# Ranks of own rows in PSUM, and one ScalarE activation for a root and its reciprocal, in a recommender kernel

## Chip, cores and metric

One core of one Trainium2 chip. The metric is the device time of one execution in microseconds (us); lower is better. The kernel before takes 754.7 us, the median of 3 runs (753.03 to 755.13).

## What is computed

2048 examples; each has one item, one user and 100 history users. The users are rows of a table of 62500 x 128, the items of one of 12500 x 128. An index beyond the end of its table gives the table's last row.

```python
items_emb = item_table[items]
user_emb = user_table[users]
hist_emb = user_table[history_users]                       # 2048 x 100 x 128
scores = jnp.einsum('bhd,bd->bh', hist_emb, user_emb)
user_his_emb = jnp.einsum('bh,bhd->bd', scores, hist_emb)
x = jnp.concatenate([items_emb, user_his_emb, user_emb], axis=1)
x = _dice(_batchnorm(x @ W1 + b1, g1, be1), a1)            # 384 -> 1024
x = _dice(_batchnorm(x @ W2 + b2, g2, be2), a2)            # 1024 -> 512
return x @ W3 + b3
```

`_batchnorm` takes mean and variance over the 2048 examples and divides by `sqrt(var + 1e-5)`. `_dice` takes, for each example, the mean over the features and `var = sum((x - avg)**2 + 0.001)`, then `ps = sigmoid((x - avg) / sqrt(var))` and `ps * x + (1 - ps) * alpha * x`. So there are two roots over features (8 and 4 values to a partition) and two over examples.

## The kernel before

**The gather stream.** Most history indices point at the last row, so the kernel sorts examples by how many do, cuts them into 16 tiles of 128, and fetches only the other rows. GpSimd (POOL) issues them one by one: each is one indirect DMA of 128 rows of the user table (`gather`, L525) into a ring of 16 slots, `rows`, in groups of four. Ahead of a group GpSimd waits for `idx_ready` (VectorE has written the group's indices, L854) and for `rows_free` (ScalarE has read the slots' old rows, L1253). After the third gather of each group it relays to VectorE that the group before has landed (`arrived`, L532).

VectorE handles a group in `weigh`: the product of four slots with the user's row, which lies in PSUM (L839), a sum over 128 (L845), a mask (L849), and the copy of the next indices (L854). ScalarE scales the four slots by the scores (L1253), and TensorE sums the scaled rows into PSUM (L1528). In between, VectorE sorts the next tile's keys eight at a time (L751, L755, L760). While the stream runs, TensorE also does layer 1 of the tile before (L1499, L1508), and VectorE its statistics (L832).

**Placing rows.** A matmul with 0/1 matrices moves the examples' rows to their sorted places. VectorE makes these matrices in two ways, both as one SCALAR_TENSOR_TENSOR that compares a rank, broadcast over 128 columns, with `col_no`, which lies in SBUF. For histories it is `find_places` (L716), whose ranks `rank` lie in PSUM bank 0. For the users' and items' own rows it is `find_own_places`, twice for each tile: five ranks at once (L724, 640 elements), then a loop over what is left, here one pass (L729, 128 elements). Its ranks `own_rank` lie in SBUF and are written twice, at the start, by L743:

```python
nc.vector.tensor_reduce(own_rank[:, i, :], by_slot, AX_X, ALU.add).then_inc(own_ranked, 1)        # L743
nc.vector.scalar_tensor_tensor(own_places[i], own_rank[:, i, 0:OWN_SLOTS].unsqueeze(2).to_broadcast(shape),
                               -float(t * P), col_no[:, 0:P].unsqueeze(1).to_broadcast(shape), ...)  # L724
```

In a tile the two calls stand behind `weigh` of the first and of the second group (in the order of VectorE's instructions), so near the start of the tile.

**Layer 1's batch norm.** ScalarE loads the table of Sqrt ahead with an activation on a dummy (L1306). VectorE makes the variance of the 8 blocks (up to L993), ScalarE takes the root (L1312, `bn_s`), VectorE the reciprocal (L995, `bn_r`), the scale and the shift (L997 to L1001). Meanwhile TensorE runs 40 filler matmuls (`keep_busy`, L1488). Then ScalarE (L1318), VectorE (L1005) and GpSimd (L561) normalise.

**Dice of layer 1 and layer 2, in 9 chunks** c of examples: two of 128, then seven of 256. For a chunk TensorE sums the features (`average`, L1619 and L1627), VectorE subtracts (`center`, L1013), ScalarE squares (L1338, L1341), VectorE halves the squares to `sq_sum` (L1023, L1026, L1029), TensorE sums them over partitions (`variance`, L1635), ScalarE takes the root (`take_root`, L1326), VectorE the reciprocal (`invert`, L1051) into PSUM, VectorE multiplies (`scale`, L1060), ScalarE takes the sigmoid (`open_gate`, L1348), VectorE mixes (`mix`, L1069), and TensorE multiplies with W2 (`product`, L1604). TensorE's order from chunk 2 on: `product(c, 0)`, `variance(c + 1)`, `product(c, 1)`, the average for c + 2, `product(c, 2)`, `product(c, 3)`. ScalarE loads a table ahead of each root and another ahead of each sigmoid.

**The end.** Layer 2's batch norm is again root (L1382), reciprocal (L1117), scale and shift. Then TensorE transposes tiles to examples-in-partitions (L1681, L1688, L1699), VectorE counts statistics (L1133, L1137). For the first eight tiles ScalarE takes the root (L1397), VectorE the reciprocal (L1165) and the argument (L1146); for the other eight GpSimd takes the inverse root by Newton steps (L586 to L599). ScalarE takes the sigmoid (L1402), VectorE sums (L1152), TensorE moves results home (L1708).

Of the kernel before, what the change touches and what calls it, by code (L numbers as in the profile page):

```python
# [6 lines left out]
P = 128  # L7
# [24 lines left out]
CHUNK = 256  # L32
# [6 lines left out]
def recommender_kernel(nc, items, users, history, item_table, user_table, W1, b1, g1, be1, a1,  # L39
# [33 lines left out]
    with ExitStack() as ctx:  # L73
# [69 lines left out]
        own_rank = sb("own_rank", [P, 2, TILES])  # L143
# [57 lines left out]
        bn_s = sb("bn_s", [P, M1])  # L201
# [10 lines left out]
        root = [sb(f"root{i}", [P, CHUNK]) for i in range(2)]  # L212
# [3 lines left out]
        root2 = sb("root2", [P, TILES])  # L216
# [22 lines left out]
        rank = ps[:, 0, 2 * P:2 * P + TILES]  # L239
        rank_bins = ps[:, 1, 144:144 + TILES]  # L240
# [112 lines left out]
        inverted = sem("inverted")  # L353
# [109 lines left out]
        def _(pool):  # L463
# [118 lines left out]
            def invert_root(of):  # L582
# [14 lines left out]
                pool.wait_ge(inv2_step, 2)  # L597
# [26 lines left out]
        def _(dve):  # L624
# [370 lines left out]
            nc.vector.reciprocal(bn_r[:, :], bn_s[:, :]).then_inc(bn_step[0], 1)  # L995
            dve.wait_ge(bn_step[0], n + 6)
            nc.vector.tensor_tensor(scale1[:, :], bn_r[:, :], g1c, ALU.mult).then_inc(bn_step[0], 1)  # L997
            dve.wait_ge(bn_step[0], n + 7)
            nc.vector.tensor_tensor(bn_m[:, :], bn_m[:, :], scale1[:, :], ALU.mult).then_inc(bn_step[0], 1)
            dve.wait_ge(bn_step[0], n + 8)  # L1000
# [52 lines left out]
            def scale(c):  # L1053
# [26 lines left out]
            invert(0)  # L1080
# [5 lines left out]
            invert(1)  # L1086
# [4 lines left out]
            invert(2)  # L1091
# [3 lines left out]
            for c in range(3, N_SPANS):  # L1095
# [6 lines left out]
                invert(c)  # L1102
# [14 lines left out]
            nc.vector.reciprocal(bn_r[:, 0:M2], bn_s[:, 0:M2]).then_inc(bn_step[1], 1)  # L1117
            dve.wait_ge(bn_step[1], M2 + 1)
            nc.vector.tensor_tensor(scale2[:, :], bn_r[:, 0:M2], g2c, ALU.mult).then_inc(bn_step[1], 1)
            dve.wait_ge(bn_step[1], M2 + 2)  # L1120
            nc.vector.tensor_tensor(bn_m[:, 0:M2], mv[:, 0:M2, 0], scale2[:, :], ALU.mult).then_inc(bn_step[1], 1)
            dve.wait_ge(bn_step[1], M2 + 3)
# [16 lines left out]
            def spread(of):  # L1139
                dve.wait_ge(bn_step[1], M2 + 3 + of.stop)  # L1140
# [3 lines left out]
            def make_args(of, before):  # L1144
                dve.wait_ge(inv2_step, before)
# [36 lines left out]
        def _(act):  # L1182
# [123 lines left out]
            nc.scalar.activation(root_dry[:, :], ones[:, 0:1], ACT.Sqrt)  # L1306
# [5 lines left out]
            nc.scalar.activation(bn_s[:, :], bn_v[:, :], ACT.Sqrt, bias=bn_eps[:, 0:1], scale=2.0 / TILES).then_inc(bn_rooted[0], 1)  # L1312
# [69 lines left out]
            nc.scalar.activation(bn_s[:, 0:M2], mv[:, 0:M2, 1], ACT.Sqrt, bias=bn_eps[:, 0:1]).then_inc(bn_rooted[1], 1)  # L1382
# [14 lines left out]
            nc.scalar.activation(root2[:, 0:EARLY], var2[:, 0:EARLY], ACT.Sqrt).then_inc(rooted2, 1)  # L1397
# [365 lines left out]
```

## Time and profile before

| | |
|---|---|
| median of 3 runs | 754.7 us |
| the profiled execution's own time | 753.7 us |
| its span, first to last instruction | 751.9 us |
| around the span | 1.8 us |
| mean granted TensorE clock | 0.842 of full |
| gathers of the stream (L525) | 432, from 24.94 to 574.28 us |
| batch norm 1 and first chunks | about 580 to 619 us |
| steady chunks | 619 to 717 us |
| batch norm 2 and the end | 717 to 752 us |

All durations come from this one execution. A row of a timeline gives start and duration in us, the engine, the line, the operation, output and inputs; the bracket says how long the engine sat idle before it and what ended that. PE is the matmul side of TensorE, PEld its weight load, DVE VectorE, ACT ScalarE, POOL GpSimd.

### The profile page before, as it was taken

Reading aid. Unit: us, or ns where it says so; the run is one execution under the profiler, and the core shown is the slowest. Engines: PE = TensorE matmul, PEld = TensorE weight load, DVE = VectorE, ACT = ScalarE, POOL = GpSimd, SP = SyncE. Lnnn points to the kernel's source line nnn. Section 1 sums busy time; section 2 is a strip of 40 time slices with the busy share of each in tenths; the row PEclk is TensorE's granted clock in tenths of the full one; section 3 lists DMA queues with packets and bytes.
Section 4 is the critical chain, followed back from the end, with each engine's and each line's share of the span. In section 5 each row is a group of like instructions: output and inputs, shape, how many; then the busy total and the mean of one; then the engine's idle time right before and its main releaser. Section 6 shows DMA issues by size and latency. Waiting matters only on the chain.

```text
span 751.9 us, 13818 instructions
## 1 busy us (share of the span) xinstructions
PE 569.9 (76%) x3161; PEld 456.3 (61%) x3161; DVE 513.3 (68%) x1339; ACT 343.8 (46%) x879; POOL 495.2 (66%) x580
## 2 busy tenths in 40 slices
PE   4565677576767775859676875867848989999988
PEld 4553455355545563637454663755628988888878
DVE  8684847384746575665848567575575799998477
ACT  4032344234424252524343543434426778785276
POOL 7677777777777777777777777777774525800064
PEclk9777687768776887778695978879869999999999
DMA  6323122222222212221122222222221000000000
GB/s 205 116 53 55 50 55 53 53 53 54 54 53 51 54 51 53 54 53 50 50 54 52 52 52 53 51 53 53 52 54 34 1 1 2 0 1 1 0 1 1
DMA packets 17229, 34.51 MB, mean 46 GB/s; under 512 B 8104, under 2 KB 8400, under 8 KB 17168
## 3 DMA queue, kind: packets, MB, share of 16 engines
q0 software_dynamic: 14208, 29.13, 15.7%
q1 hardware_dynamic: 2960, 4.67, 1.9%
q8 instruction: 26, 0.43, 0.2%
q14 instruction: 35, 0.29, 0.1%
HBM read 33.76 MB, written 0.01 MB: 45 GB/s over the span
## 4 chain that ended last, share of the span: by engine, by line
PE 30%; issue 27%; DMA 14%; POOL 11%; DVE 10%; ACT 4%; DVEq 1%; ACTq 1%; POOLq 1%
DMA rows<-in_L_rec_user_table_dram,slot_idx 14%; PE ps L1604 13%; POOL rows L525 11%; PE ps L1439 3%; PE ps L1528 3%; ACT scaled L1253 2%; DVE prod L839 2%; DVE work L845 1%; PE ps L1619 1%; PE ps L1418 1%; PE ps L1541 1%; PE ps L1688 1%; ACTq L1253 1%; PE ps L1699 1%; PE ps L1508 1%
## 5 line engine op out<-in xcount | busy, mean ns | idle before, releaser
L525 POOL DMA_INDIRECT rows<-in_L_rec_user_table_dram,slot_idx x432 | 416.0, 963 | 135.4 <-issue 107.9
L1528 PE MATMUL ps<-scaled,ident 128*128 (+1 forms) x204 | 135.3, 752 | 126.3 <-ACT scaled L1253 126.3
L1253 ACT ACTIVATE scaled<-rows,work (+1 forms) x408 | 130.8, 398 | 137.3 <-DVE work L849 126.3
L839 DVE TENSOR_TENSOR prod<-rows,ps 128x512 f32<-128x512 f32 x122 | 83.5, 685 | 146.5 <-POOLq L532 140.7
L1528 PEld LDWEIGHTS ps<-scaled,ident 128*128 128x128 f32 x204 | 36.5, 224 | 167.4 <-issue 157.6
L1604 PE MATMUL ps<-h,w 128*128 128x256 f32 (+1 forms) x576 | 113.3, 356 | 1.0 <-DVE h L1069 1.0
L1604 PEld LDWEIGHTS ps<-h,w 128*128 128x128 f32 x576 | 99.6, 191 | 12.7 <-issue 1.2
L845 DVE TENSOR_REDUCE work<-prod 128x512 f32 (+1 forms) x122 | 83.6, 686 | 9.7
L1439 PEld LDWEIGHTS ps<-wide,h 128*128 128x128 f32 x512 | 73.0, 223 | 12.2 <-issue 12.2
L1439 PE MATMUL ps<-wide,h 128*128 128x104 f32 x512 | 72.5, 304 | 0.0
L1499 PEld LDWEIGHTS ps<-both_T,w 128*128 128x128 f32 x512 | 62.0, 192 | 13.9 <-issue 13.9
L1499 PE MATMUL ps<-both_T,w 128*128 128x128 f32 x512 | 62.4, 275 | 0.0
L561 POOL TENSOR_SCALAR h<-h,scale,shift 128x256 f32<-128x256 f32 (+1 forms) x29 | 22.1, 775 | 38.8 <-DVE h L1069 28.9
L716 DVE SCALAR_TENSOR_TENSOR h<-ps,col_no 128x1024 f32<-128x1024 f32 (+1 forms) x34 | 39.1, 1159 | 8.2 <-ACT ranked L1216 6.1
L579 POOL TENSOR_SCALAR wide<-wide,scale,shift 128x512 f32<-128x512 f32 x1 | 0.9, 912 | 66.2 <-DVE shift L1123 66.2
L1541 PE MATMUL ps<-end_rows,ident 128*128 128x512 f32 x30 | 23.3, 869 | 27.9 <-ACT end_rows L1269 27.9
L1287 ACT ACTIVATE both_T<-ps 128x384 f32<-128x384 f32 (+1 forms) x16 | 7.7, 484 | 72.7 <-PE ps L1564 68.6
L1235 ACT ACTIVATE h<-ps,par 128x128 f32<-128x128 f32 x128 | 36.4, 375 | 9.7 <-PE ps L1508 8.9
L1216 ACT ACTIVATE ranked<-ps 128x104 f32<-128x104 f32 x16 | 4.1, 257 | 78.6 <-PE ps L1439 78.6
L849 DVE SCALAR_TENSOR_TENSOR work<-wide,ends_f,work (+1 forms) x122 | 27.3, 224 | 16.8 <-DVE work L845 11.5
L1455 PE MATMUL ps<-wide 128*128 128x128 f32 x160 | 27.4, 310 | 4.7 <-DVE wide L724 4.7
L1508 PE MATMUL ps<-both_T,w 128*128 128x128 f32 x240 | 29.4, 276 | 0.6 <-ACT both_T L1287 0.6
(234 smaller groups left out, 936.2 us busy)
## 6 DMA issues: line engine op xcount, KB each, us to landing
rows<-in_L_rec_user_table_dram,slot_idx POOLq DMA_INDIRECT x432, 2.5
w<-in_L_rec_W_dram SPq DMA_DIRECT2D x1, 2048.0 KB, 16.2
w<-in_L_rec_W_dram SPq DMA_DIRECT2D x1, 1536.0 KB, 8.2
h<-in_r_history_users_dram SPq DMA_DIRECT2D x2, 400.0 KB, 3.4
wide<-in_L_rec_user_table_dram,own_idx POOLq DMA_INDIRECT x5, 6.3
wide<-in_L_rec_item_table_dram,own_idx POOLq DMA_INDIRECT x5, 6.5
last_row<-in_L_rec_user_table_dram SPq DMA_DIRECT2D x1, 64.0 KB
last_item<-in_L_rec_item_table_dram SPq DMA_DIRECT2D x1, 64.0 KB
```

Of the source, the lines that this page charges most:

```text
L525: nc.gpsimd.indirect_dma_start(rows[:, s, :], None, user_table, bass.IndirectOffsetOnAxis(slot_idx[:, s:s + 1], 0)).then_inc(landed[s], 16)
L716: nc.vector.scalar_tensor_tensor(places[:, of, j, :], rank.rearrange("p (m j) -> p m j", j=2)[:, of, j].unsqueeze(2).to_broadcast(shape), ...
L839: nc.vector.tensor_tensor(prod[:, :, :], rows[:, at, :], user_now.unsqueeze(1).to_broadcast([P, GROUP, D]), ALU.mult).then_inc(multiplied, 1)
L845: nc.vector.tensor_reduce(raw[:, pair], prod[:, :, :], AX_X, ALU.add).then_inc(dotted, 1)
L1235: nc.scalar.activation(h1[:, m, t * P:(t + 1) * P], l1_ps[:, m, :], ACT.Identity, bias=b1c[:, m:m + 1]).then_inc(l1_kept, 1)
L1253: sc = nc.scalar.activation(to, rows_flat[:, bass.ds(at + j * D, D)], ACT.Copy, scale=score[:, bass.ds(pair + j, 1)])
L1439: mm = nc.tensor.matmul(rows_ps, places[:, m, j, :], people[:, 2 * m + j, :], start=(j == 0 and m == 0), stop=(j == 1 and m == M1 - 1), sk ...
L1499: nc.tensor.matmul(l1_ps[:, m, :], w1[:, k, m * P:(m + 1) * P], both_T[:, of:of + P], start=(k == 0 and m == blocks.start), stop=False, sk ...
L1508: mm = nc.tensor.matmul(l1_ps[:, m, :], w1[:, 1, m * P:(m + 1) * P], pooled_T[:, :] if t == TILES - 1 else both_T[:, 2 * P:3 * P], start=F ...
L1528: mm = nc.tensor.matmul(ps[:, 1, :], ident[:, :], scaled[:, bass.ds(at, GROUP * D)], start=first, stop=False, skip_group_check=True)
L1541: mm = nc.tensor.matmul(quarter_ps, ident[:, :], end_rows[:, :, :], start=False, stop=False, skip_group_check=True)
L1604: mm = nc.tensor.matmul(l2_ps[c % 2][:, o, 0:w], w2[:, k, o * P:(o + 1) * P], h1[:, k, chunk(c)], start=(k == 0), stop=(k == M1 - 1))
```

## The change

`own_rank` becomes a view of PSUM bank 0, columns 288 to 320, beside `rank` at columns 256 to 272. Every pair of Sqrt on ScalarE and reciprocal on VectorE becomes one activation, Abs_reciprocal_sqrt, with the same scale and bias, whose output is where the reciprocal wrote: in SBUF for both batch norms and for the first eight tiles at the end, in PSUM bank 5 for the chunks. Semaphore counts follow. GpSimd's Newton steps stay.

```diff
-        own_rank = sb("own_rank", [P, 2, TILES])
-        bn_s = sb("bn_s", [P, M1])
-        root = [sb(f"root{i}", [P, CHUNK]) for i in range(2)]
-        root2 = sb("root2", [P, TILES])
         rank = ps[:, 0, 2 * P:2 * P + TILES]
+        own_rank = ps[:, 0, 2 * P + 2 * TILES:2 * P + 4 * TILES].rearrange("p (i s) -> p i s", s=TILES)
...
             dve.wait_ge(bn_rooted[0], 1)
-            nc.vector.reciprocal(bn_r[:, :], bn_s[:, :]).then_inc(bn_step[0], 1)
-            dve.wait_ge(bn_step[0], n + 6)
             nc.vector.tensor_tensor(scale1[:, :], bn_r[:, :], g1c, ALU.mult).then_inc(bn_step[0], 1)
...
-            def invert(c):
-                w = spans[c][1]
-                dve.wait_ge(rooted, c + 1)
-                nc.vector.reciprocal(inv_ps[c % 2][:, 0:w], root[c % 2][:, 0:w]).then_inc(inverted, 1)
-
             def scale(c):
                 w = spans[c][1]
-                dve.wait_ge(inverted, c + 1)
+                dve.wait_ge(rooted, c + 1)
...
             dve.wait_ge(bn_rooted[1], 1)
-            nc.vector.reciprocal(bn_r[:, 0:M2], bn_s[:, 0:M2]).then_inc(bn_step[1], 1)
-            dve.wait_ge(bn_step[1], M2 + 1)
             nc.vector.tensor_tensor(scale2[:, :], bn_r[:, 0:M2], g2c, ALU.mult).then_inc(bn_step[1], 1)
...
                     dve.wait_ge(rooted2, 1)
-                    nc.vector.reciprocal(inv2[:, first], root2[:, first]).then_inc(inv2_step, 1)
-                    make_args(first, 1)
+                    make_args(first)
...
-            nc.scalar.activation(root_dry[:, :], ones[:, 0:1], ACT.Sqrt)
+            nc.scalar.activation(root_dry[:, :], ones[:, 0:1], ACT.Abs_reciprocal_sqrt)
...
-            nc.scalar.activation(bn_s[:, :], bn_v[:, :], ACT.Sqrt, bias=bn_eps[:, 0:1], scale=2.0 / TILES).then_inc(bn_rooted[0], 1)
+            nc.scalar.activation(bn_r[:, :], bn_v[:, :], ACT.Abs_reciprocal_sqrt, bias=bn_eps[:, 0:1], scale=2.0 / TILES).then_inc(bn_rooted[0], 1)
...
                 if c >= 2:
-                    act.wait_ge(inverted, c - 1)
-                nc.scalar.activation(root[c % 2][:, 0:w], var_ps[:, 0:w], ACT.Sqrt, bias=var_eps[:, 0:1]).then_inc(rooted, 1)
+                    act.wait_ge(arg_ready, c)
+                nc.scalar.activation(inv_ps[c % 2][:, 0:w], var_ps[:, 0:w], ACT.Abs_reciprocal_sqrt,
+                                     bias=var_eps[:, 0:1]).then_inc(rooted, 1)
...
-            nc.scalar.activation(bn_s[:, 0:M2], mv[:, 0:M2, 1], ACT.Sqrt, bias=bn_eps[:, 0:1]).then_inc(bn_rooted[1], 1)
+            nc.scalar.activation(bn_r[:, 0:M2], mv[:, 0:M2, 1], ACT.Abs_reciprocal_sqrt, bias=bn_eps[:, 0:1]).then_inc(bn_rooted[1], 1)
...
-            nc.scalar.activation(root2[:, 0:EARLY], var2[:, 0:EARLY], ACT.Sqrt).then_inc(rooted2, 1)
+            nc.scalar.activation(inv2[:, 0:EARLY], var2[:, 0:EARLY], ACT.Abs_reciprocal_sqrt).then_inc(rooted2, 1)
```

## Rows read from the trace of the kernel before

**Rows 1.** Windows: us, busy us (and count) of PE, PEld, DVE, ACT, POOL; clock, DMA share, GB/s

```profile
24.00:575.00 551.00, 387.12 (x2067) 290.58 (x2067) 350.67 (x1055) 213.23 (x687) 416.03 (x432) 0.79 0.21 52
...
554.00:563.00 9.00, 5.96 (x22) 4.38 (x22) 6.86 (x18) 2.83 (x8) 6.87 (x8) 0.53 0.22 54
563.00:575.00 12.00, 8.97 (x75) 8.27 (x72) 7.78 (x25) 7.64 (x25) 8.54 (x10) 1.00 0.20 50
...
619.00:717.00 98.00, 98.00 (x456) 85.99 (x455) 80.41 (x90) 62.22 (x78) 25.06 (x37) 1.00 0.00 1
```

**Rows 2.** The gathers' line: the page's group, then the line's own view (ns min/median/max)

```profile
L525 POOL DMA_INDIRECT rows<-in_L_rec_user_table_dram,slot_idx x432 | 416.0, 963 | 135.4 <-issue 107.9
...
L525 POOL DMA_INDIRECT rows<-in_L_rec_user_table_dram,slot_idx x432: 938/944/1558, 24.9 to 573.3; - x144
```

**Rows 3.** Waits of all engines: us in total, times, longest

```profile
DVE prod L839 <- POOLq L532: 140.7, 58, 4.8
```

**Rows 4.** Timeline, VectorE and GpSimd in two stretches of the stream

```profile
234.47 0.82 DVE L724 SCALAR_TENSOR_TENSOR work<-own_rank,col_no 128x640 f32<-128x640 f32 x1
234.55 1.56 POOL L525 DMA_INDIRECT rows<-in_L_rec_user_table_dram,slot_idx  x1 [0.30 <-issue]
...
263.23 1.23 DVE L716 SCALAR_TENSOR_TENSOR h<-ps,col_no 128x1024 f32<-128x1024 f32 x1 [0.18 <-ACT ranked L1216]
...
263.88 0.94 POOL L525 DMA_INDIRECT rows<-in_L_rec_user_table_dram,slot_idx  x1 [0.30 <-issue]
```

**Rows 5.** VectorE's groups by form: count, busy us, mean ns, idle before

```profile
L716 DVE SCALAR_TENSOR_TENSOR h<-ps,col_no 128x1024 f32<-128x1024 f32 x30 | 36.7, 1222 | 8.1 <-ACT ranked L1216 6.1
...
L724 DVE SCALAR_TENSOR_TENSOR wide<-own_rank,col_no 128x640 f32<-128x640 f32 x16 | 13.1, 818 | 1.2 <-issue 1.2
...
L729 DVE SCALAR_TENSOR_TENSOR more_places<-own_rank,col_no 128x128 f32<-128x128 f32 x32 | 9.1, 286 | 0.0
...
L716 DVE SCALAR_TENSOR_TENSOR h<-ps,col_no 128x512 f32<-128x512 f32 x4 | 2.5, 683 | 0.0
```

**Rows 6.** Timeline, where a ring slot is freed late in a tile's start

```profile
413.12 1.28 ACT L1253 ACTIVATE scaled<-rows,work  x4
...
416.30 0.94 POOL L525 DMA_INDIRECT rows<-in_L_rec_user_table_dram,slot_idx  x1 [0.30 <-issue]
```

**Rows 7.** Timeline, chunk 2 of the dice and the matmuls behind it

```profile
605.85 0.47 ACT L1326 ACTIVATE root<-ps,var_eps 128x256 f32<-128x256 f32 x1 [0.73 <-PE ps L1635]
...
606.36 1.76 DVE L1051 RECIPROCAL ps<-root 128x256 f32<-128x256 f32 x1 [1.09 <-ACT root L1326]
607.74 1.28 ACT L1348 ACT_TABLE_LOAD   x1
608.15 2.29 DVE L1060 TENSOR_TENSOR work<-work,ps 128x2048 f32<-128x2048 f32 x1
...
610.47 1.91 ACT L1348 ACTIVATE work<-work 128x2048 f32<-128x2048 f32 x1 [1.45 <-DVE work L1060]
...
613.98 3.69 PE L1604 MATMUL ps<-h,w 128*128 128x256 f32 x16 [1.02 <-DVE h L1069]
...
618.58 0.67 PE L1635 MATMUL ps<-sq_sum,ones 128*128 128x256 f32 x2 [0.91 <-DVE sq_sum L1029]
```

**Rows 8.** Timeline, batch norm 1 beside TensorE's filler matmuls

```profile
580.37 4.63 PE L1488 MATMUL ps<-ident 128*128 128x128 f32 x40
...
583.26 0.20 DVE L995 RECIPROCAL bn_r<-bn_s 128x8 f32<-128x8 f32 x1 [0.37 <-ACT bn_s L1312]
...
584.10 3.57 ACT L1318 ACTIVATE h<-h,shift,scale 128x128 f32<-128x128 f32 x9 [0.87 <-DVE shift L1001]
```

**Rows 9.** Timeline, the two small reciprocals behind layer 2

```profile
719.71 0.18 DVE L1117 RECIPROCAL bn_r<-bn_s 128x4 f32<-128x4 f32 x1 [0.54 <-ACT bn_s L1382]
...
731.51 0.16 DVE L1165 RECIPROCAL inv<-root 128x8 f32<-128x8 f32 x1
731.71 0.99 DVE L1146 SCALAR_TENSOR_TENSOR minus_arg<-mv,inv 128x8 f32<-128x8 f32 x1
```

More of the change, by code:

```diff
@@ L352, in recommender_kernel @@
         rooted = sem("rooted")
-        inverted = sem("inverted")
         arg_ready = sem("arg_ready")
@@ L596, in invert_root @@
                     nc.gpsimd.tensor_tensor(y, x, y, ALU.mult).then_inc(guessed if i < 2 else inv2_step, 1)
-                pool.wait_ge(inv2_step, 2)
+                pool.wait_ge(inv2_step, 1)
                 pool.wait_ge(means_turned, 1)
@@ L994, in _ @@
             dve.wait_ge(bn_rooted[0], 1)
-            nc.vector.reciprocal(bn_r[:, :], bn_s[:, :]).then_inc(bn_step[0], 1)
+            nc.vector.tensor_tensor(scale1[:, :], bn_r[:, :], g1c, ALU.mult).then_inc(bn_step[0], 1)
             dve.wait_ge(bn_step[0], n + 6)
-            nc.vector.tensor_tensor(scale1[:, :], bn_r[:, :], g1c, ALU.mult).then_inc(bn_step[0], 1)
+            nc.vector.tensor_tensor(bn_m[:, :], bn_m[:, :], scale1[:, :], ALU.mult).then_inc(bn_step[0], 1)
             dve.wait_ge(bn_step[0], n + 7)
-            nc.vector.tensor_tensor(bn_m[:, :], bn_m[:, :], scale1[:, :], ALU.mult).then_inc(bn_step[0], 1)
-            dve.wait_ge(bn_step[0], n + 8)
             nc.vector.tensor_tensor(shift1[:, :], be1c, bn_m[:, :], ALU.subtract).then_inc(bn_ready[0], 1)
@@ L1046, in halve_blocks, with scale @@
                     nc.vector.tensor_tensor(col_sum[:, 0:w], half[:, 0, :], half[:, 1, :], ALU.add).then_inc(col_summed, 1)
-            def invert(c):
+            def scale(c):
                 w = spans[c][1]
                 dve.wait_ge(rooted, c + 1)
-                nc.vector.reciprocal(inv_ps[c % 2][:, 0:w], root[c % 2][:, 0:w]).then_inc(inverted, 1)
-            def scale(c):
-                w = spans[c][1]
-                dve.wait_ge(inverted, c + 1)
                 m = M1 if c else M1 // 2
@@ L1079, in _ @@
             center(1)
-            invert(0)
             scale(0)
@@ L1085, in _ @@
             center(2)
-            invert(1)
             scale(1)
@@ L1090, in _ @@
             mix(1)
-            invert(2)
             scale(2)
@@ L1101, in _ @@
                     halve_blocks(c + 1, False)
-                invert(c)
                 count_chunk(c - 2)
@@ L1116, in _ @@
             dve.wait_ge(bn_rooted[1], 1)
-            nc.vector.reciprocal(bn_r[:, 0:M2], bn_s[:, 0:M2]).then_inc(bn_step[1], 1)
+            nc.vector.tensor_tensor(scale2[:, :], bn_r[:, 0:M2], g2c, ALU.mult).then_inc(bn_step[1], 1)
             dve.wait_ge(bn_step[1], M2 + 1)
-            nc.vector.tensor_tensor(scale2[:, :], bn_r[:, 0:M2], g2c, ALU.mult).then_inc(bn_step[1], 1)
+            nc.vector.tensor_tensor(bn_m[:, 0:M2], mv[:, 0:M2, 0], scale2[:, :], ALU.mult).then_inc(bn_step[1], 1)
             dve.wait_ge(bn_step[1], M2 + 2)
-            nc.vector.tensor_tensor(bn_m[:, 0:M2], mv[:, 0:M2, 0], scale2[:, :], ALU.mult).then_inc(bn_step[1], 1)
-            dve.wait_ge(bn_step[1], M2 + 3)
             nc.vector.tensor_tensor(shift2[:, :], be2c, bn_m[:, 0:M2], ALU.subtract).then_inc(bn_ready[1], 1)
@@ L1139, in spread, with make_args @@
             def spread(of):
-                dve.wait_ge(bn_step[1], M2 + 3 + of.stop)
+                dve.wait_ge(bn_step[1], M2 + 2 + of.stop)
                 nc.vector.tensor_scalar(var2[:, of], mv3[:, of, 1], float(D2), D2 * DICE_EPS,
                                         ALU.mult, ALU.add).then_inc(var2_ready, 1)
-            def make_args(of, before):
-                dve.wait_ge(inv2_step, before)
+            def make_args(of):
                 nc.vector.scalar_tensor_tensor(minus_arg[:, of], mv3[:, of, 0], -1.0, inv2[:, of],
```

## The prediction

> **What bounds the kernel now.** I read the windows first. From 24 to 575 us, three quarters of the span, the busiest engine is GpSimd, and all it does is issue the 432 gathers. From 619 to 717 TensorE is busy in all of the 98 us, at full clock [rows 1]. So there are two bounds one after the other, and a stage's gain must be read against its own.
>
> Next the gathers. They take 416.0 us in sum, with 135.4 us of idle time around them, most of which is released by nothing but "issue" [rows 2]: after each gather stand 0.30 us [rows 4]. A gather and its gap, 0.944 + 0.30, times 432 is 537 us, and the stream lasts from 24.9 to 574.3, 549 us [rows 2]. So GpSimd runs without a pause and sets the length of the stage. The waits say the same from the other side: VectorE waited 140.7 us in 58 places for GpSimd's relay of landed rows [rows 3]. Whatever makes a gather longer makes the stage longer.
>
> Then which gathers are long. The median is 0.944 us, the longest 1.558 [rows 2]. I laid all 432 against VectorE's instructions. 24 take over 0.965 us, the first at 27.44 (1.44 us), the last at 530.03 (1.15 us), and each of them was issued while VectorE was in an instruction whose two tensor inputs both lie in SBUF: 23 times in L724 or L729, the ones that read `own_rank`, once in another. In [rows 4] L724 ends at 235.29; the gather issued at 234.55 takes 1.56 us, that is 0.62 too many, and 0.62 is what was left of L724 (0.74) less 0.12. The others fit the same way. Against that, 26 gathers were issued inside an L716, which does the same comparison on a rank in PSUM, and none of them is longer than 0.947; one is shown, issued 0.65 us into an L716 with 0.58 us of it left [rows 4]. So the delay hangs on where the rank lies, not on the comparison or its output.
>
> **Part 1: `own_rank` in PSUM.** What goes: the sum of the delays. By the median it is 416.0 - 432 x 0.944 = 8.2 us [rows 2]. All of it lies ahead of 531 us, and GpSimd never pauses behind it, so I count it in full. Does something else become late? The cover is the margin between the release of a ring slot and the gather that needs it. The indices come earlier than the slots, since VectorE copies them before ScalarE has scaled. For the slots, in [rows 6] the four scalings end at 414.40 and the gather starts at 416.30, so 1.9 us; two delays of 0.16 and 0.61 us lie in that tile ahead of it, and without them 1.1 us are left. In the other later tiles the margin is the same or wider, in most about 3 us; only in the first tile the delays ahead use up nearly all of it. There the next late thing is ScalarE's release, and I allow 0.3 us. With 0.2 for the use of the median, 7.7 to 8.4 us; I take 8.2.
>
> What it costs on VectorE: 32 L724 and 32 L729 [rows 5] read PSUM instead of SBUF. The form with PSUM takes 683 ns for 512 elements and 1222 for 1024, so 1.053 ns each, and 683 + 128 x 1.053 = 818 ns for 640. L724 takes 818 from SBUF [rows 5]. I take no cost. The same line gives 683 - 384 x 1.053 = 279 ns for 128, and L729 takes 286; what no row shows is a rank in PSUM at an address held in a register. The cover for either is the margin above, 1.1 us in a tile of four such instructions; without it each 0.1 us would cost 0.4 in a tile. The two writes of L743 lie ahead of the first gather with nothing beside them; by the same comparison they change by under 0.01 us.
>
> The Trainium skill, page "VectorE: DVE Perf Modes", section "The TRN2 errata", gives VectorE a fixed part of 58 cycles from SBUF and 120 from PSUM at 0.96 GHz, so by it an instruction moved to PSUM would take 65 ns more, an estimate of 4.1 us over the 64. The rows above don't show it, and even so it would be 0.26 us in a tile, on an engine that waits.
>
> **Part 2: the reciprocal in the chunks.** 9 reciprocals go, 1.76 us each for 256 columns [rows 7]. In the steady chunks they lie beside matmuls that leave no gap [rows 1], so they are worth nothing there; the cover is TensorE. What counts is the run-up, chunks 0 to 2. Chunks 0 and 1 find TensorE busy with averages and with `product(0)`; it has no gap from 590.9 to 613. Then come two: 1.02 us ahead of `product(2, 0)`, waiting for `mix(2)`, and 0.91 ahead of `variance(3)`, waiting for `sq_sum` [rows 7]. That is 1.93 us and the most that this part can give.
>
> Worked through: the new activation ends where the root ended, 606.33, so `scale(2)` goes from 606.38 to 608.67 instead of from 608.15. The sigmoid can't follow at once: ScalarE loads its table from 607.74 to 609.02 [rows 7], which was hidden and is not now. So the sigmoid goes from 609.03 to 610.94, 1.4 us earlier and not 1.8. `center(3)` ends at 610.9, `mix(2)` starts at 610.96, its first half is done at 612.2, and `product(2, 0)` starts when TensorE is free, at 612.96: 1.02 gained. The squares of chunk 3 and their halving come 1.6 us earlier, so `sq_sum` at 616.85, and `variance(3)` at 616.95 instead of 618.58: 1.6 us gained in all. Two small waits of 0.04 and 0.17 us at the next variances go too. I take 1.8; bounds 1.0 and 2.1. The added wait, `arg_ready`, is for a `scale` two chunks back; behind it on ScalarE are a normalisation and the sigmoid, and it has long been passed.
>
> **Part 3: the small ones.** Batch norm 1: the reciprocal (0.20 us) goes from a serial chain, but the fillers hold TensorE until 585.00 [rows 8], and the first block is normalised by about 584.6, so nothing is gained while they stand; without them it would be 0.2. Batch norm 2: nothing covers it, 0.18 and a step of 0.04 [rows 9], so 0.2. The first eight tiles: the reciprocal of 0.16 us goes [rows 9]. The argument behind it takes 0.99 us against 0.16 to 0.2 for its size, and ends as one of GpSimd's multiplications ends; coming 0.2 us earlier it may slip ahead (0.8 gained) or end as before (0). I take 0.2. GpSimd's and SP's queues get nothing new.
>
> **The sum.** 8.2 + 1.8 + 0.2 + 0.2 = 10.4 us. Against the profiled execution's own 753.7 us (span 751.9 and 1.8 around it) that is 743.3. The median of the runs is 1.0 us above it, so I forecast 744.3.
>
> **What no term holds** is the granted clock in tile 15. From 554 to 563 it was 0.53, so near 1.2 GHz, after a stretch in which TensorE had mostly waited, and from 563 on 2.4 GHz [rows 1]. Busy were 5.96 us at the low level; at full clock up to 3.0 us would go, and if the stretch ends later about as much is added. The stream's shift may move it either way.
>
> **Rivals.**
> (a) **The delays don't reach the end**: gathers are still held (then it is the instruction, not the rank's place), or GpSimd waits for ScalarE for as long. Then 2.2 us are left: 752.5, within 0.3%. Against it stand 26 undisturbed gathers and margins of 1.1 us and more. 7%.
> (b) **More table loads**: if the new function's table doesn't serve Identity or Square, a load of 1.28 us [rows 7] stands behind the activation of batch norm 1, of chunk 0 or 1 and of batch norm 2, 3.8 us in all: 748.1. For it: loads are placed by need, and no row shows this function. Against it: Sqrt's table serves both, as no load stands between L1312 and L1318 or L1341. 8%. The Trainium skill, page "ScalarE: Activation LUTs", section "Table sets: the hidden batching unit", says that cheap functions stand in every set; by it nothing is added.
> (c) **VectorE becomes the bound of the tile's start**: its four instructions on `own_rank` get longer by x each. A margin of about 3 us, 2.7 behind the change, hides 4x up to x = 0.7. To end slower, 15 tiles must lose 10.4 + 2.3 us, so 0.85 each, x = 0.9. The nearest row is L1146, which took 0.8 more than its like [rows 9]. At x = 0.9 the time is 744.3 + 15 x 0.9 = 757.8, at x = 1.0 764. 3%.
>
> **Numbers.** A difference under 0.3%, 2.3 us, can't be told from none here; the runs shown span 2.1. My forecast has 82%, (a) 7%, (b) 8%, (c) 3%. So faster 0.90, same 0.07, slower 0.03. The range: down 3.0 by the clock and 0.6 by the argument, 740.7; up 3.0 by the clock and 0.8 by the run-up, 748.1, which takes in (b), and 748.6 with 0.5 from part 1.
>
> **What to look for after.** Right: L525 sums to about 408 us, its longest gather under 1.0, its last one near 565; L724 at 818 ns; no reciprocal in the chunks; no gap ahead of `product(2, 0)` and one of some 0.3 ahead of `variance(3)`; the sigmoid of chunk 2 starting as its load ends; TensorE without gaps after that; the first averages starting right behind the fillers. Wrong: gathers of 1.5 us that remain, GpSimd's gaps over 0.30 released by ScalarE or VectorE, more than 21 table loads, or a low clock beyond the fillers.

## The result, and the profile after

The changed kernel takes 742.3 us, the median of 8 runs (741.5 to 745.0), against 755.1 for the kernel before (753.0 to 757.3, 8 runs): 12.8 us less, a ratio of 0.984, 95% interval 0.982 to 0.986. The forecast was 744.3. The profiled execution of the new kernel took 744.74 us itself (span 743.0, mean clock 0.845), so it lies 2.4 above its median, where that of before lay 1.4 below its own. The two profiles are only 9.0 us apart. Where the other 3.8 are is part of the question.

The whole difference of the two profiled executions, milestone by milestone. Each is the start of an instruction in the two timelines:

| stretch | before | after | change |
|---|---|---|---|
| start to first gather | 24.94 | 24.21 | -0.73 |
| first to last gather | 548.40 | 540.80 | -7.60 |
| last gather to the copy of tile 15's pooled rows | 4.82 | 7.20 | +2.38 |
| to the first average | 6.68 | 6.69 | 0.0 |
| to `variance(3)` | 33.74 | 31.94 | -1.80 |
| to the inverse root of batch norm 2 | 100.80 | 100.60 | -0.20 |
| to the transfer of the result | 30.37 | 29.39 | -0.98 |
| to the end | 3.95 | 3.91 | -0.04 |

The last row reaches to the end of the execution's own time, 1.8 us of which lie around the span. The first row is not the change's doing: over the twelve executions below the first gather starts at 24.2 us in nine, at 24.4 in one, whose kernel has one more copy ahead of it, and at 24.9 in two, one of them this profile of before and the other a form of the changed kernel.

**The gathers.** The page's group of the line, then the line's own view (ns min/median/max, first and last start), then VectorE's groups by form:

```profile
L521 POOL DMA_INDIRECT rows<-in_L_rec_user_table_dram,slot_idx x432 | 407.6, 943 | 135.5 <-issue 114.9
...
L521 POOL DMA_INDIRECT rows<-in_L_rec_user_table_dram,slot_idx x432: 938/944/954, 24.2 to 565.0; - x144
...
  ACT scaled L1234: 2.5, 5
```

```profile
L720 DVE SCALAR_TENSOR_TENSOR wide<-ps,col_no 128x640 f32<-128x640 f32 x16 | 13.1, 819 | 1.2 <-issue 1.2
...
L725 DVE SCALAR_TENSOR_TENSOR more_places<-ps,col_no 128x128 f32<-128x128 f32 x32 | 9.0, 282 | 0.0
```

Compare [rows 2] and [rows 5]. The longest gather is now 954 ns and the shortest 938: none is held. The instructions that moved to PSUM take what they took in SBUF, 819 against 818 ns and 282 against 286. The sum is 8.4 us less, the stream 7.6 less. Behind the missing part stands a new wait, which the view of the line names: GpSimd idles for ScalarE, 2.5 us in five places. The timeline shows its one large case, 1.0 us over the usual gap (a shorter pause ahead of a later gather gives 0.3 back):

```profile
92.95 0.94 POOL L521 DMA_INDIRECT rows<-in_L_rec_user_table_dram,slot_idx  x1 [0.30 <-issue]
93.13 1.28 ACT L1234 ACTIVATE scaled<-rows,work  x4
...
95.21 0.94 POOL L521 DMA_INDIRECT rows<-in_L_rec_user_table_dram,slot_idx  x1 [1.32 <-ACT scaled L1234]
```

The idle time is 1.32 us instead of 0.30. The four scalings end at 94.41, and the gather that needed their slots starts at 95.21, so the release has to lead the gather by 0.8 us. It is 0.80 too in the three other executions that show such a wait (gathers at 94.85, 95.17 and 55.54 us).

**The run-up.** Beside [rows 7], the same stretch (starts and durations in us):

```profile
599.05 0.60 PE L1617 MATMUL ps<-sq_sum,ones 128*128 128x256 f32 x2
...
599.48 10.76 PE L1586 MATMUL ps<-h,w 128*128 128x128 f32 x80
599.68 0.45 ACT L1307 ACTIVATE ps<-ps,var_eps 128x256 f32<-128x256 f32 x1 [1.34 <-PE ps L1617]
...
600.16 2.29 DVE L1049 TENSOR_TENSOR work<-work,ps 128x2048 f32<-128x2048 f32 x1 [1.67 <-ACT ps L1307]
601.57 1.28 ACT L1330 ACT_TABLE_LOAD   x1
...
602.86 1.91 ACT L1330 ACTIVATE work<-work 128x2048 f32<-128x2048 f32 x1
...
610.84 0.67 PE L1617 MATMUL ps<-sq_sum,ones 128*128 128x256 f32 x2 [0.60 <-DVE sq_sum L1023]
```

The inverse root into PSUM takes 0.45 us, where the root into SBUF took 0.47, and the reciprocal of 1.76 is gone. The sigmoid starts at 602.86, just as the table load ends (602.85): the load is the next thing in its way. TensorE runs through from 599.05 to 610.24 without the gap of 1.02 us, and 0.60 of the 0.91 ahead of `variance(3)` remain.

**Both sides of it.** Batch norm 1, tile 15 and the end, in the timeline of after:

```profile
556.04 3.78 PE L1490 MATMUL ps<-both_T,w 128*128 128x128 f32 x16 [0.58 <-ACT both_T L1268]
...
563.49 1.95 PE L1481 MATMUL ps<-both_T,w 128*128 128x128 f32 x16
...
574.43 4.63 PE L1470 MATMUL ps<-ident 128*128 128x128 f32 x40
...
577.31 0.17 DVE L991 TENSOR_TENSOR scale<-bn_r,par 128x8 f32<-128x8 f32 x1 [0.37 <-ACT bn_r L1293]
...
578.90 3.74 PE L1601 MATMUL ps<-h,mean_of 128*128 128x128 f32 x32
...
711.77 0.16 DVE L1102 TENSOR_TENSOR scale<-bn_r,par 128x4 f32<-128x4 f32 x1 [0.54 <-ACT bn_r L1364]
...
723.32 0.47 DVE L1128 SCALAR_TENSOR_TENSOR minus_arg<-mv,inv 128x8 f32<-128x8 f32 x1
```

And the windows (columns as in [rows 1]):

```profile
545.00:554.00 9.00, 5.25 (x17) 3.68 (x18) 6.68 (x19) 3.54 (x10) 6.82 (x8) 0.50 0.22 53
554.00:562.00 8.00, 6.22 (x31) 5.63 (x30) 4.36 (x11) 3.73 (x12) 6.17 (x7) 0.63 0.22 58
562.00:567.00 5.00, 4.51 (x38) 4.42 (x39) 3.11 (x11) 2.74 (x10) 3.04 (x4) 1.00 0.20 45
619.00:710.00 91.00, 91.00 (x428) 80.27 (x427) 64.48 (x77) 55.33 (x71) 24.50 (x36) 1.00 0.00 1
```

The steady chunks are bound by TensorE as before, all 91 us of the window. Ahead of the last gather (565.01) the granted clock was 0.50 for long, so 1.2 GHz. The clock's records put its return to 2.4 GHz at 559.9, 5.1 us before that gather; in the profile of before it returned at 562.5, 10.8 us before the last one (573.34). The 16 matmuls of L1490 at 556.04 lie at the low level and take 3.78 us; 16 of the same shape at 563.49, at the high level, take 1.95.

### The profile page after: what moved, and what is told of

Read it like the earlier page. It is cut to its first block, busy times and chain, and to the rows that moved or that the text cites. A ratio compares the mean times of both kernels' runs of the same rounds, so it can differ in the third digit from the quotient of the medians.

```text
span 743.0 us, 13806 instructions
## 1 busy us (share of the span) xinstructions
PE 570.1 (77%) x3161; PEld 457.8 (62%) x3161; DVE 500.0 (67%) x1327; ACT 343.2 (46%) x879; POOL 486.6 (65%) x580
## 4 chain that ended last, share of the span: by engine, by line
PE 34%; issue 25%; DMA 11%; DVE 10%; POOL 9%; ACT 6%; ACTq 2%; DVEq 1%; POOLq 1%
PE ps L1586 14%; DMA rows<-in_L_rec_user_table_dram,slot_idx 11%; POOL rows L521 9%; PE ps L1510 4%; PE ps L1421 3%; ACT scaled L1234 3%; PE ps L1543 2%; DVE prod L835 2%; ACTq L1234 1%; PE ps L1523 1%; DVE work L841 1%; PE ps L1601 1%; PE ps L1490 1%; PE ps L1670 1%; ACT end_rows L1250 1%
## 5 line engine op out<-in xcount | busy, mean ns | idle before, releaser
L521 POOL DMA_INDIRECT rows<-in_L_rec_user_table_dram,slot_idx x432 | 407.6, 943 | 135.5 <-issue 114.9
L1421 PEld LDWEIGHTS ps<-wide,h 128*128 128x128 f32 x512 | 76.3, 232 | 13.9 <-issue 13.9
L1421 PE MATMUL ps<-wide,h 128*128 128x104 f32 x512 | 76.0, 314 | 1.1 <-DVE h L712 1.1
L1481 PE MATMUL ps<-both_T,w 128*128 128x128 f32 x512 | 62.3, 275 | 0.0
L712 DVE SCALAR_TENSOR_TENSOR h<-ps,col_no 128x1024 f32<-128x1024 f32 (+1 forms) x34 | 39.1, 1159 | 9.2 <-ACT ranked L1197 6.9
L1523 PE MATMUL ps<-end_rows,ident 128*128 128x512 f32 x30 | 21.1, 794 | 27.6 <-ACT end_rows L1250 27.6
L1216 ACT ACTIVATE h<-ps,par 128x128 f32<-128x128 f32 x128 | 36.4, 375 | 10.5 <-PE ps L1490 9.3
L1490 PE MATMUL ps<-both_T,w 128*128 128x128 f32 x240 | 31.1, 286 | 0.6 <-ACT both_T L1268 0.6
```

What stands on the lines that cost most here:

```text
L521: nc.gpsimd.indirect_dma_start(rows[:, s, :], None, user_table, bass.IndirectOffsetOnAxis(slot_idx[:, s:s + 1], 0)).then_inc(landed[s], 16)
L712: nc.vector.scalar_tensor_tensor(places[:, of, j, :], rank.rearrange("p (m j) -> p m j", j=2)[:, of, j].unsqueeze(2).to_broadcast(shape), ...
L1216: nc.scalar.activation(h1[:, m, t * P:(t + 1) * P], l1_ps[:, m, :], ACT.Identity, bias=b1c[:, m:m + 1]).then_inc(l1_kept, 1)
L1421: mm = nc.tensor.matmul(rows_ps, places[:, m, j, :], people[:, 2 * m + j, :], start=(j == 0 and m == 0), stop=(j == 1 and m == M1 - 1), sk ...
L1481: nc.tensor.matmul(l1_ps[:, m, :], w1[:, k, m * P:(m + 1) * P], both_T[:, of:of + P], start=(k == 0 and m == blocks.start), stop=False, sk ...
L1490: mm = nc.tensor.matmul(l1_ps[:, m, :], w1[:, 1, m * P:(m + 1) * P], pooled_T[:, :] if t == TILES - 1 else both_T[:, 2 * P:3 * P], start=F ...
```

## The experiments

Differences in the medians are against the runs of the kernel before on the same chip: for the first four, 754.6 us (752.1 to 757.4, 20 runs).

**The rank alone.**

```diff
-        own_rank = sb("own_rank", [P, 2, TILES])
+        own_rank = ps[:, 0, 2 * P + 2 * TILES:2 * P + 4 * TILES].rearrange("p (i s) -> p i s", s=TILES)
```

> The kernel before with own_rank in PSUM and nothing else of the change. Theory (a gather is held while VectorE reads two SBUF inputs, and each held time reaches the end): all 432 gathers under 1.0 us, their sum 407.6 us, the time 7 to 9 us under that of before, so about 747; the reciprocals stay. Rival (the gathers are held whatever memory the rank is in): gathers of 1.5 us remain and the time is that of before, 755.

Measured 744.1 us (743.8 to 746.9, 5 runs), ratio 0.9867, interval 0.9844 to 0.9889: 10.5 us less, which is more than the 7 to 9 expected. The gathers' group on its page:

```profile
L525 POOL DMA_INDIRECT rows<-in_L_rec_user_table_dram,slot_idx x432 | 407.5, 943 | 134.4 <-issue 111.0
```

No gather over 0.96 us; first to last 539.65 us; the run-up stays at 33.74. So the rank's place carries nearly all of the gain.

**The activation alone.** The changed kernel with `own_rank` back in SBUF:

```diff
-        own_rank = ps[:, 0, 2 * P + 2 * TILES:2 * P + 4 * TILES].rearrange("p (i s) -> p i s", s=TILES)
+        own_rank = sb("own_rank", [P, 2, TILES])
```

> The changed kernel with own_rank back in SBUF. Theory: 24 or so long gathers, sum near 416 us, and a gain of 2.2 to 3 us from the chunks' run-up and the small reciprocals, so about 752.5. Rival (the activations bring what the change gained beyond my forecast): a gain of 4.5 us or more, so 750.5 or less.

Measured 752.6 us (750.3 to 756.0, 12 runs), ratio 0.997, interval 0.9953 to 0.9986: 2.0 us less, just under the 2.2 to 3 expected. 24 gathers are long again (sum 417.4, longest 1.60), the run-up takes 31.94 as in the full change. 10.5 and 2.0 make 12.5 of the 12.8: within their intervals the two parts add up.

**The other input moved instead.** The ranks stay in SBUF, and the comparison reads its column numbers from a copy in PSUM:

```diff
+        col_ps = ps[:, 0, 3 * P:4 * P]
...
+            nc.vector.tensor_copy(col_ps, col_no[:, :]).then_inc(col_copied, 1)
...
-                                               -float(t * P), col_no[:, 0:P].unsqueeze(1).to_broadcast(shape),
+                                               -float(t * P), col_ps.unsqueeze(1).to_broadcast(shape),
...
-                                                   -float(t * P), col_no[:, 0:P],
+                                                   -float(t * P), col_ps,
```

> The kernel before with the other input moved: own_rank stays in SBUF, and L724 and L729 read a copy of col_no in PSUM. Theory (what holds GpSimd is that both inputs lie in SBUF): as with the rank moved, no gather over 1.0 us, about 747. Rival (it is the rank's broadcast read from SBUF that does it): gathers of 1.5 us remain, 755.

Measured 745.5 us (744.6 to 747.2, 4 runs), ratio 0.9874, interval 0.9848 to 0.9899: 9.1 us less. The sum is 408.7 us (its median gather takes 947 ns, which makes 1.3 us of it) and one gather is long. It runs beside the one other instruction that held a gather before, whose inputs both still lie in SBUF. VectorE and GpSimd in the timeline of this kernel:

```profile
28.05 0.81 DVE L727 SCALAR_TENSOR_TENSOR work<-own_rank,ps 128x640 f32<-128x640 f32 x1
...
28.18 0.95 POOL L527 DMA_INDIRECT rows<-in_L_rec_user_table_dram,slot_idx  x1 [0.30 <-issue]
...
28.78 0.28 DVE L732 SCALAR_TENSOR_TENSOR more_places<-own_rank,ps 128x128 f32<-128x128 f32 x1
...
28.98 0.67 DVE L781 TENSOR_TENSOR h<-bin_ends,tile_floor 128x496 f32<-128x496 f32 x1
...
29.43 1.03 POOL L527 DMA_INDIRECT rows<-in_L_rec_user_table_dram,slot_idx  x1 [0.30 <-issue]
```

The gather at 28.18 starts inside L727, which reads `own_rank` from SBUF, and takes 0.95: one input in SBUF holds nobody. L781 reads two, ends at 29.65, and leaves 0.22 us at the gather's start; less 0.12 that is 0.10, and the gather takes 0.09 more than the median. So it is neither the rank nor its address but the number of inputs in SBUF. The Trainium skill, page "SBUF — State Buffer", section "Who interferes with whom", says as a rule that a VectorE instruction with two SBUF inputs contends with a GpSimd instruction that reads SBUF. For instructions with inputs of 128 columns and more these rows agree, down to the one gather.

For a short one they don't. The mask in `weigh` (L849) also has both its tensor inputs in SBUF, four columns of each. In the profile of before, a gather is issued 0.01 us into it:

```profile
337.65 0.22 DVE L849 SCALAR_TENSOR_TENSOR work<-wide,ends_f,work  x1
337.66 0.94 POOL L525 DMA_INDIRECT rows<-in_L_rec_user_table_dram,slot_idx  x1 [0.30 <-issue]
...
338.11 0.82 DVE L724 SCALAR_TENSOR_TENSOR wide<-own_rank,col_no 128x640 f32<-128x640 f32 x1
```

By the sum above it should take some 0.1 us longer, and it takes 0.94. Over the twelve profiles 45 gathers are issued with 0.15 us or more of an L849 left, and none takes over 0.947. Nor do the two exclude each other in both directions here: the L724 that begins 0.45 us into this gather takes its usual 0.82 us and leaves the gather at 0.94. Held is the gather that is issued while a long instruction is under way.

**Making it worse.** If two inputs in SBUF are the cause, histories' ranks in SBUF must hold gathers too, though nothing is added to any engine (the copy `rank_sb` is made in every version). In the changed kernel `find_places` reads a copy of its ranks in SBUF from tile 1 on:

```diff
-                                               rank.rearrange("p (m j) -> p m j", j=2)[:, of, j].unsqueeze(2).to_broadcast(shape),
+                                               (rank_sb[:, :] if t else rank).rearrange("p (m j) -> p m j", j=2)[:, of, j].unsqueeze(2).to_broadcast(shape),
```

> The changed kernel in which the places of histories (L712 there, 1.22 us each) read their ranks from SBUF from tile 1 on. Theory: some 25 gathers that are issued inside such an instruction are held for what is left of it, 0.5 us in the mean and up to 1.1, so the gathers' sum is 10 to 15 us more than 407.6 and the time 752 to 757. Rival (held gathers cost the end little): the gathers' sum rises as much but the time stays within 3 us of 742.

Measured 751.1 us (749.8 to 753.5, 7 runs), ratio 0.9943: 3.5 us less than the kernel before beside it, where the full change gave 12.8. So 9.3 us of the gain are gone (8.8 by the bare medians), just under what was expected. 21 gathers are long. One of them, in the timeline of this kernel:

```profile
193.11 1.22 DVE L712 SCALAR_TENSOR_TENSOR h<-rank_sb,col_no 128x1024 f32<-128x1024 f32 x1 [0.62 <-ACT ranked L1197]
...
193.16 1.99 POOL L521 DMA_INDIRECT rows<-in_L_rec_user_table_dram,slot_idx  x1 [0.31 <-issue]
```

L712 ends at 194.33, 1.17 after the gather began; less 0.12 that is 1.05, and 1.99 is 1.05 over the median. The sum grew by 12.1 us (419.7), the stream by 10.9 (551.68): here too most of the held time reaches the end.

**Where the activation gains.** The next two kernels, those with fillers and the repeats ran later, on two other chips: on one the kernel before has a median of 757.6 us (11 runs), on the other, which ran the early chunks and the kernel before again, it took 757.5 in one run. One has the new activation in chunks 3 to 8 only, the other (with `c < 3` in the place of `c >= 3`) in chunks 0 to 2 only; the rest is as before but for the waits that follow from it, part of them shown:

```diff
             def invert(c):
+                if c >= 3:
+                    return
                 w = spans[c][1]
...
+                if c >= 3:
+                    nc.scalar.activation(inv_ps[c % 2][:, 0:w], var_ps[:, 0:w], ACT.Abs_reciprocal_sqrt, bias=var_eps[:, 0:1]).then_inc(rooted, 1)
+                    return
                 nc.scalar.activation(root[c % 2][:, 0:w], var_ps[:, 0:w], ACT.Sqrt, bias=var_eps[:, 0:1]).then_inc(rooted, 1)
```

> The kernel before with the new activation in chunks 3 to 8 alone; chunks 0 to 2 and both batch norms keep root and reciprocal. Theory (from chunk 3 on the reciprocals lie beside TensorE without gaps and are worth nothing): from the first average to the variance of chunk 3 33.7 us as before, from there to layer 2's root 100.6 to 100.8 us against 100.8. Rival (each of the six saves its 1.76 us, or a part): 90 to 99 us for that stretch.

> The new activation in chunks 0 to 2 only, the root and VectorE's reciprocal in chunks 3 to 8, and the own rows' ranks in SBUF as before. If the run-up of the chunks is where the activation gains, the stretch from the start of the first averages to the start of the variance of chunk 3 takes 32.0 us, as with the activation everywhere, and not 33.7; the stretch from there to the root of the second normalisation stays at 100.8 (rival: the activation gains in the steady chunks too, then it is this stretch that shows it, by more than 0.3). The gathers keep some 24 instructions of over 0.965 us each. Time against the kernel before: 1.5 to 2.5 us less in the stretches named; the whole execution by one look 751 to 756.

One execution of each. From the first average to `variance(3)`: 33.74 us with the late chunks, 32.27 with the early ones, against 33.74 before and 31.94 with all. From there to batch norm 2: 100.60 and 100.67, against 100.80 and 100.60. TensorE ahead of `variance(3)` in the timelines, of the late chunks' kernel and then of the early chunks':

```profile
618.80 3.69 PE L1612 MATMUL ps<-h,w 128*128 128x256 f32 x16 [1.02 <-DVE h L1074]
...
623.40 0.67 PE L1643 MATMUL ps<-sq_sum,ones 128*128 128x256 f32 x2 [0.91 <-DVE sq_sum L1029]
```

```profile
610.80 10.76 PE L1612 MATMUL ps<-h,w 128*128 128x128 f32 x80
...
622.28 0.67 PE L1643 MATMUL ps<-sq_sum,ones 128*128 128x256 f32 x2 [0.71 <-DVE sq_sum L1029]
```

Removing the six late reciprocals, each 1.76 us, gives 0.1 to 0.2 us: from `variance(3)` to batch norm 2 the five executions with a root in the steady chunks take 100.67 to 100.80, the seven with the inverse root 100.59 or 100.60. Removing the three of the run-up gives 1.47, where 1.7 was expected. The early kernel misses 0.3 of the full change's stretch, 0.22 of it in batch norm 1, which this kernel leaves as before; the rest stands in the gap ahead of `variance(3)`, 0.71 against 0.60, and was not traced. It has one table load more than the others, 22: ScalarE loads a table between batch norm 1's root and chunk 0's inverse root, so the two functions don't share one.

```profile
588.08 0.30 ACT L1317 ACTIVATE bn_s<-bn_v,bn_eps 128x8 f32<-128x8 f32 x1
...
597.15 1.28 ACT L1332 ACT_TABLE_LOAD   x1
598.45 0.34 ACT L1332 ACTIVATE ps<-ps,var_eps 128x128 f32<-128x128 f32 x1
```

The two executions took 758.1 and 757.1 us. The second is 1.1 above the range expected, on a chip that is slower than the one the range was made for, and one execution cannot tell 2 us.

**Tile 15's clock.** The changed kernel with 6, and in another with 12, filler matmuls behind each group of rows in tile 14, so that TensorE is busier before the low stretch; and the changed kernel again beside them:

```diff
                 with pe.Fori(g0 + GROUPS, g1) as g:
                     add_rows(g, t)
+                    if t == TILES - 2:
+                        keep_busy(6)
```

> The changed kernel with 6 filler matmuls behind each group's sum in tile 14, from its fifth group on, where TensorE mostly waits. Theory (the 2 to 3 us between executions of one kernel are the granted clock of tile 15, whose layer-1 matmuls and sums are on the path): with TensorE busier ahead of tile 15 the clock is at the upper of its two levels there more often, pooled_T is made some 5 us behind the last gather and not 7, and the median falls by 0 to 2 us, to 740.5 to 742.3. Rival (the spread comes from elsewhere): the time and its spread stay, 742.3 and 3.5 us.

> As e7_fill6 with 12 fillers, which keep TensorE busy for some three quarters of tile 14. Theory: no stretch at the lower level between 530 us and the end of layer 1, pooled_T 5 us or less behind the last gather in the profile, median 739.5 to 741.5, and under 2 us between the executions. Rival: as with 6 fillers, 742.3, or slower, as the sums behind the fillers come later.

> The changed kernel once more, beside the two with fillers and on the same chip. Both theories: 742.3, within 1.5 us; its profile shows whether a second execution has the lower clock in tile 15 at another place than the first.

Medians 743.8 (742.9 to 746.1, 6 runs), 743.2 (742.3 to 743.6, 5 runs) and 743.4 (743.0 to 744.0, 4 runs); ratios 0.9823, 0.9812 and 0.9812 with intervals of about 0.0025 to either side. No gain from the fillers that can be told from none, and both expectations missed. With 12 the median is 743.2 where 739.5 to 741.5 was expected, and the low level isn't gone: with the fillers the clock is at 1.00 from 544 to 550 us, but behind that it stands at 0.50 again in the whole of 551 to 557. In the repeat without fillers it was low from 543 to 556 and back from 556 on. So there is less of the low level with them, but it ends 6.3 us ahead of the last gather and not 9.1. The windows of the kernel with 12 fillers, then of the repeat:

```profile
544.00:550.00 6.00, 3.58 (x26) 2.75 (x26) 5.18 (x16) 3.34 (x10) 4.49 (x5) 1.00 0.20 55
551.00:557.00 6.00, 5.42 (x25) 5.02 (x25) 3.31 (x8) 2.89 (x9) 4.52 (x5) 0.50 0.21 55
```

```profile
556.00:565.00 9.00, 7.02 (x59) 6.74 (x60) 5.04 (x17) 6.21 (x21) 6.83 (x8) 0.99 0.20 53
```

The repeat of the changed kernel reproduces the ratio, 0.981 beside 0.984, on a chip that is slower for both.

**The kernel before, again.**

> The kernel before, unchanged, for a second profiled execution. Theory: the medians of the two kernels are further apart (12.8 us) than their first profiled executions (9.0 us) because the stretch from the last gather to the transposed pooled rows of tile 15 varies from one execution to the next with the granted clock at that moment (4.8 us in that of before, 7.2 in that of after). Then this stretch is between 4.8 and 7.3 here too and the rest of the execution agrees with the first one within 1 us, the stretch of gathers at 548 to 551. Rival: the stretch belongs to the kernel, so that before always has 4.8; then it has 4.8 again.

Own time 756.38 us. The stretch from the last gather to the copy is 5.42, not 4.82, as the theory has it; but the stream is 551.37 instead of 548.40, which is outside the 548 to 551 expected and no agreement within 1 us. The gathers' group on its page:

```profile
L525 POOL DMA_INDIRECT rows<-in_L_rec_user_table_dram,slot_idx x432 | 419.6, 971 | 134.1 <-issue 101.8
```

Its gathers sum to 419.6 us, 3.6 more than in the first profile of the same program.

**All executions side by side.** One profile each. The gathers' sum and the length of the stream:

| ranks of own rows in SBUF | sum | first to last | | in PSUM | sum | first to last |
|---|---|---|---|---|---|---|
| before | 416.0 | 548.40 | | after | 407.6 | 540.80 |
| before, again | 419.6 | 551.37 | | after, again | 408.6 | 541.02 |
| activation alone | 417.4 | 549.89 | | rank alone | 407.5 | 539.65 |
| late chunks | 421.6 | 553.38 | | 6 fillers | 407.6 | 540.13 |
| early chunks | 420.1 | 551.92 | | 12 fillers | 407.6 | 539.53 |
| mean | 418.9 | 551.0 | | mean | 407.8 | 540.2 |

Two things go into the differences of a column. In the late and the early chunks and in after, again the median gather takes 947 ns instead of 944, which is 1.3 us in the sum. The rest is how long the held gathers are held. Between the two profiles of the kernel before, with 944 in both, all of the 3.6 us lie there: the gather issued inside the second tile's second L724, for one, is held 0.21 us in the first (89.67) and 0.62 in the second (88.96). The three sums over 419 in the left column are from the two later chips, so the runs don't separate what the execution does from what the chip does.

And how long before the last gather the clock returned to 2.4 GHz, with the time from that gather to the copy of tile 15's pooled rows:

| execution | clock back, us ahead | to the copy, us |
|---|---|---|
| before | 10.8 | 4.82 |
| both ranks in SBUF | 10.3 | 5.09 |
| rank alone | 9.6 | 5.43 |
| columns in PSUM; after, again | 9.1; 9.1 | 5.38; 5.37 |
| before, again; late chunks | 8.9; 8.9 | 5.42; 5.37 |
| 12 fillers; 6 fillers | 6.3; 6.0 | 5.98; 6.33 |
| early chunks; activation alone; after | 5.2; 5.1; 5.1 | 7.17; 7.20; 7.20 |

## Why the prediction was right, and where its steps were not

**The bound.** As forecast, and shown from several sides. GpSimd's issue of gathers sets the stage, and the held gathers were what the change took off it. Moving either input ends the delays of these instructions, and giving others two SBUF inputs brings delays back.

**The size of part 1** was the main miss: 8.2 us forecast, bounds 7.7 to 8.4; 10.5 measured with the rank alone, and 10.8 between the mean lengths of the stream. The step that failed is "by the median it is 416.0 - 432 x 0.944 = 8.2". The arithmetic is right for that execution, but how long a gather is held depends on where it falls in VectorE's instruction, and this differs from one execution to another: the five sums with ranks in SBUF lie between 416.0 and 421.6, and the one profile at hand was the lowest. On the mean it is 11.1 in the sums. I gave the bounds of this term from the inexactness of the median, and none for this draw. One reading beside it was wrong too: GpSimd does pause behind 531 us, for 0.97 us ahead of the gather at 543.39. It does so in every execution of either kernel, so the difference is not touched.

**The margin.** I counted 1.9 us at 416.30 and 1.1 behind the change, and allowed 0.3 for the first tile. But a release has to lead the gather by 0.8 us, so every margin was 0.8 too wide. And I took from a tile's margin only the delays inside that tile. The second tile has 1.9 us by the same count in the profile of before, and one delay of 0.21 of its own. In the profile of after, though, its gather could have come 1.9 us earlier, by all four delays since the start (1.2 us) and the earlier first gather, while the scalings end at 94.41 instead of 94.21. So GpSimd waited: its gap at 95.21 is 1.0 us longer than the usual 0.30, and 0.6 longer in the repeat and in the kernel with the columns in PSUM. A gap released by ScalarE was one of my signs of being wrong, and here it is. In the executions of the rank alone and of both filler kernels it falls in the first tile instead, at 54 to 56 us, with idle times of 0.64, 0.96 and 0.53. It costs 0.2 to 1.0 us once, and behind it the stream stands later and the other margins hold.

**VectorE's price.** Zero, as taken: 819 and 282 ns. The estimate of 65 ns more, worked out from the page "VectorE: DVE Perf Modes" of the Trainium skill, is not seen: over 32 instructions of each form the difference is +1 and -4 ns. Its 4.1 us didn't appear, and rival (c) with it.

**Part 2.** 1.8 forecast; 1.57 from the start of the first `center` to `variance(3)` and 0.20 behind it, so 1.77. The order of events was the one worked out: the load of the sigmoid's table became the limit, and the gap ahead of `product(2, 0)` closed. Only the split is off. The gap ahead of `variance(3)` kept 0.60 us where some 0.3 was forecast. What made it up is that the 80 matmuls which now run without a break take 10.76 us, where 64 and 16 took 7.31 and 3.69, so 0.24 less.

**Part 3.** Batch norm 1 gave 0.23 us where I wrote nothing. The step that failed is "nothing is gained while they stand": the fillers release the first average, but the 32 matmuls of the averages then waited for the last normalised blocks. They took 3.96 us before and 3.74 after (578.90), so cover for the first block was no cover for the eighth. Batch norm 2 gave 0.22, as forecast. The reciprocal of the first eight tiles gave nothing by itself, where 0.2 was in the sum. The argument behind it took 0.27 to 0.28 us in five of the six executions with the reciprocal and 0.99 in the sixth, which is the profile that I read; with the inverse root it took 0.47 in five of six and 1.20 in the other. Where it is short the first sigmoid starts 12.6 and 12.4 us after batch norm 2's root, and that 0.2 is batch norm 2's gain alone; where it is long, 13.35 and 13.18. So "coming 0.2 us earlier it may slip ahead" named the wrong cause. It slips or not in either kernel, and is worth 0.8 us each time; why it falls one way or the other was not tried.

**The clock in tile 15**, which no term held, was a real unknown and smaller than allowed: the stretch takes 4.8 to 7.2 us over twelve executions, on the whole the longer, the later the clock returned, so 2.4 between the ends where I gave 3 either way. It is also why the two first profiles are closer than the medians: before drew the shortest of these stretches, after the longest, and before the smallest sum of gathers. That makes 2.4 and 2.7 us; the other way went 0.7 of the first gather and 0.8 of the argument, so 3.6 of the 3.8. What decides when the low stretch ends stays open; the fillers in tile 14 didn't settle it.

**The rivals.** (a) would have left 24 long gathers or an equal wait on ScalarE; there is none of the first and 1.0 us of the second. (b): the table loads are 21 as before, and batch norm 1's activation goes on to the normalisation without one, so its table serves Identity and, in chunk 0, Square. Its own table is another than Sqrt's, as the early chunks show, but the full change never puts one behind the other. (c): above.

**The sum.** With what the runs showed: 10.5 for the rank, 1.8 for the run-up, 0.2 each for batch norm 1 and 2, so 12.7 against 12.8 measured. The gain forecast was 10.4, so 2.4 too small: 2.3 of it are part 1, and batch norm 1 (0.2 missed) and the eight tiles (0.2 too many) cancel, which is luck. The time was only 2.0 too high because the median of 3 runs that it starts from was 0.4 below that of 8.

## What to carry to other kernels

A stream of indirect DMAs issued by GpSimd was lengthened by the VectorE instructions beside it that read two tensors of 128 columns or more from SBUF; one with four columns did nothing. Look for issues longer than the median, see what VectorE was doing when each was issued, and move either of its inputs to PSUM if there is room. A saving on an engine off the path is worth what the bound engine's gaps show, here at most 0.2 us for six reciprocals of 1.76 and 1.5 for the three of the run-up, so read those gaps one by one. And a term that is the sum of chance overlaps needs a range of its own, as one profile is one draw of it.

## What the runs showed of the hardware

- A gather issued while VectorE is in an instruction with two SBUF inputs of 128 to 1024 columns takes longer by what is left of that instruction less 0.12 us. In the three cases worked out this gives 0.10, 1.05 and 0.62 us, and the gathers took 0.09, 1.05 and 0.62 more than the median. With one input in PSUM, either one, nothing is held. With two SBUF inputs of four columns (L849, 0.22 us) nothing is held either: 0.947 us at most in 45 cases.
- The instruction isn't held in turn: the 32 L724 of the profile of before take 0.81 to 0.83 us, those begun inside a gather too.
- The inverse root of 128x256 into PSUM took 0.45 us, the root into SBUF 0.47; for 8 columns into SBUF both took 0.30 in batch norm 1 and both 0.19 at the end. The number of table loads, 21 of 1.28 us, is the same. Where the inverse root follows a root there is one more, 22.
- A freed ring slot had to be released 0.80 us before the gather that fills it, with GpSimd otherwise idle, in all four cases.
- In all twelve profiles GpSimd stood idle for 0.9 to 1.1 us, and not 0.30, ahead of the gathers with the numbers 211 and 407 (from 0), and in three of them for 0.5 to 0.9 ahead of number 309. It was not looked into.
